# Head attention with chunks of a routed FFN: the routing chain of three batches one step later, and another order of the score halves in a pair's first step

## The chip, the cores and the metric

One core of a Trainium2 chip runs the whole program in one launch. The metric is device time in microseconds (us), as the median over runs on the chip; the profile is one execution taken by the hardware profiler. The engines are TensorE (PE for its matmuls, PEld for its weight loads), VectorE (DVE), ScalarE (ACT), GpSimd (POOL) and SyncE (SP), which only starts DMAs here.

## The reference, cut to what matters

A residual stream x of 4 batches x 1024 tokens x 128 channels goes through four layers: a linear attention, an FFN with routing, head attention, and the same FFN again. The change lies in the third, and in those pieces of the two FFNs that run between its steps.

```python
x = x + attn_a(_layernorm(x))
x = x + ffn(_layernorm(x))          # FFN 1
x = x + attn_b(_layernorm(x))       # head attention
x = x + ffn(_layernorm(x))          # FFN 2, same weights

def attn_b(x):                      # 16 heads of 64, S = 1024, float32
    q, k, v = x @ q_w[h].T + q_b[h], x @ k_w[h].T + k_b[h], x @ v_w[h].T + v_b[h]
    scores = q @ k.T / sqrt(64)
    attn = softmax(scores, axis=2)  # over the queries, for each key
    return concat_h(attn @ v) @ l_w.T + l_b

def ffn(x):                         # 8 experts, two for each token, capacity 160
    probs = softmax(x @ Wr)
    p, e = top_k(probs, 2)
    pos = cumsum(onehot(e)) - onehot(e)       # a token's place in its expert's queue
    keep = pos < 160
    buf[e, pos] += x * keep                   # scatter to slots
    y = relu(buf[e] @ W1[e] + b1[e]) @ W2[e] + b2[e]
    return sum_k(y[e, pos] * keep * p)        # gather from slots
```

The softmax runs over the queries, so that each key has its own maximum and its own sum, and the sum can be divided out of v.

## The kernel before, in words

**Steps.** Head attention goes through 4 batches x 8 pairs of heads x 8 tiles of 128 keys, 256 steps `g`, 64 a batch (`STEPS`). Below, `s` is the step in its batch, `j` = `g % 8` the step in its pair (`j` = 0 a pair's first step, 7 its last) and `pi` = `g // 8` the pair. Each engine has one loop over `g`: `c_tensor` (L1535) on PE, `c_scalar` on ACT, `c_vector` (L1668) on DVE, `c_sync` (L1711) on SP, `c_gpsimd` on POOL; semaphores tie them.

**One step on PE.** The array is used as quadrants of 64x64 in float32. A matmul reads 64 rows of the array (partitions 0 to 63 or 64 to 127) and writes one half of the partitions of a PSUM bank; two that read the same 64 rows run side by side in the columns. So the rows make two *lanes*: the lower one (partitions 0 to 63) and the upper one. `score_part` (L1126 to 1146) makes one half of a head's scores: two matmuls in one lane, from `k` (tile `kst`) with one half of the queries or from `ks` (`kst2`, the same k with its halves of partitions swapped by a DMA, `k_swap`) with the other. `scores(g, h)` (L1148) issues both halves of a head, half 0 (lower lane) and then half 1 (upper lane); the last matmul raises `c_qk`, for which `score_max` on DVE waits (the pair of banks of that head is read in one go). `context_low` (L1160) and `context_high` (L1169) multiply the probabilities with the scaled v: four parts of two matmuls a step, of which the first two bear these names and the other two stand behind the projection pieces, in `context_part`. Step `g` makes the scores of `g + 2` and the context of `g`. In program order: scores of the first head, `context_low`, `context_high`, scores of the second head, then a piece of projection work and a chunk, if there is one, among the second context parts. The first matmul of each head's scores waits for `c_exp`: ACT must have read the bank's earlier scores.

**A pair's first step.** The context accumulates over a pair's eight key tiles in two banks, and leaves them for `ctxT`: the lower bank by DVE (`ctx_low_vector`, L1201 to 1205), the upper one by ACT (`ctx_high_scalar`). `context_low` and `context_high` of the next pair wait for that (`c_ctx`). There (`last_read`, 31 steps, all pairs but the first) `context_high` stands behind the second head's scores.

**DVE and ACT in a step.** DVE: the maximum of the first head's scores (`score_max`, L1178), the scaling of v (`scale_v`, L1197), the maximum of the second head's, side work (`side_vector`, L1519), and then in steps `j` = 4 and 5 the evacuation of v (`v_evac`, L1122), in step 7 the copy of `ctxT`, in steps 6 and 7 the addition of the output projection (`out_vector`, L1109). ACT: `qk_evac` in steps 1 to 4, the evacuation of the chunk before, and the two exps (`score_exp`, L1187).

**Pieces of projection.** Steps `j` = 0 to 5 carry the next pair's projections, two of k, two of q, two of v; steps 6 and 7 the output projection of the pair before. A piece of `j` < 4 is one whole matmul with 512 or two with 256 columns; the others are four short ones (`whole` = 1 or 4).

**Chunks of the FFNs.** `chunks_of` (L1000) gives single steps of a batch a *chunk* on PE: at `ROUTE_AT[b]` = r the transposes of FFN 2's input for the batch before, two steps ("xr"); at r + 2 the router's logits ("lg"); at r + 6 the positions in the queues ("pos"). At `LN_AT` two layer-norm transposes of the next batch ("ln"), at `SLOTS_AT` three transposes of the slots ("slots"), from `EXPERTS_AT` eight times up, up, down, then three "answers". A chunk's pieces stand in the two lanes: its first halves in the upper lane ahead of the second context parts, its second halves in the lower one behind them; the second halves wait for `g_half`, raised by the last of the first halves.

**What hangs on the chain.** DVE takes the routing from the logits in five pieces (`f_route_vector`, L1435): pieces 0 to 2 in the steps r + 3 to r + 5, pieces 3 and 4 in r + 7 and r + 8. Piece 2 chooses the second expert, piece 4 writes the rows. POOL scatters the tokens to the slots from r + 9 on (`c_scatter`, L1792), two a step, and gathers the answers of an earlier batch, one a step, at `GATHER_AT` (`c_gather`, L1767). `paced` (L1735) ties both to the `c_qk` of the step. SP loads the slots two steps ahead of `SLOTS_AT`, stores the answers when the last one is done, and starts `k_swap` at `j` = 2. The gather's second half follows `norm_gpsimd` of FFN 2's input, which the transposes "xr" wait for.

Of the kernel before, what the change touches and what calls it, by code (L numbers as in the profile page):

```python
# [28 lines left out]
T = S // P  # L29
# [20 lines left out]
def bass_hybrid(nc, x, wv, bv, wg, win, wout, bout, cols_a, wr, w1, b1, w2, b2, wqkv, bqk, bvv, wl, bl, out):  # L50
    with ExitStack() as keep:
# [940 lines left out]
            return slice(h * HD, (h + 1) * HD)  # L992


        ROUTE_AT = [13, 14, 14, 14]
        LN_AT = [36, 9, 9]
        SLOTS_AT = [33, 34, 34]
        EXPERTS_AT = [38, 37, 37]

        def chunks_of(b):  # L1000
            r = ROUTE_AT[b]
            out = {r: ("xr", 0), r + 1: ("xr", 1), r + 2: ("lg", 0), r + 6: ("pos", 0)}
            if b == B - 1:
                return out
            for i in range(2):
                out[LN_AT[b] + i] = ("ln", i)
            for i in range(3):
                out[SLOTS_AT[b] + i] = ("slots", i)
                out[EXPERTS_AT[b] + 3 * E + i] = ("answers", i)
            for e in range(E):  # L1010
                at = EXPERTS_AT[b] + 3 * e
                out[at], out[at + 1], out[at + 2] = ("up", 2 * e), ("up", 2 * e + 1), ("down", e)
# [110 lines left out]
                                    src.rearrange("p b (t c) -> p b t c", c=P),  # L1123
                                    bvv_sb[:, pi % PAIRS, :].unsqueeze(1).unsqueeze(1).to_broadcast([P, 2, 2, P]), ALU.add).then_inc(c_pev, 1)

        def score_part(pe, g, h, half):  # L1126

            pi, j = g // T, g % T
            if half == 0 and j == 0:
                if h == 0:  # L1130
                    pe.wait_ge(c_hi, 4 * (pi + 1))
                if pi == 0:
                    pe.wait_ge(c_first[h], 16)
                else:
                    pe.wait_ge(c_dup[h], 16 * pi)
            if half == 0 and g == T // 2:
                pe.wait_ge(c_second[h], 16)
            if half == 0 and g > 0:
                pe.wait_ge(c_exp, 2 * g + h - 1)
            r, n = rows(half), (h + half) % 2  # L1140
            kk = (kst2 if n else kst)[pi % 2]
            for c in range(2):
                ins = nc.tensor.matmul(bank[rows(c), SC[h][n], :], kk[r, cols(2 * j + c, HD)], qst[pi % 2][r, cols(n, HALF)],  # L1143
                                       start=True, stop=True)
            if half == 1:
                ins.then_inc(c_qk, 1)

        def scores(pe, g, h):  # L1148
            for half in range(2):
                score_part(pe, g, h, half)  # L1150

        def context_part(pe, g, r, n, first):

# [365 lines left out]
        def side_vector(v, step, g):  # L1519
# [7 lines left out]
            if g in NORM_AT:  # L1527
                norm_vector(v, step, *NORM_AT[g])
            r = s - ROUTE_AT[b]
            if 3 <= r < 6:  # L1530
# [4 lines left out]
        def c_tensor(pe):  # L1535
# [4 lines left out]
            for h in range(2):  # L1540
                scores(pe, 0, h)
# [5 lines left out]
            halves = chunks = 0  # L1547
            for g in range(LAST + 1):
                pi, j = g // T, g % T
                pj = pi < NPAIRS - 1 if j < 6 else pi > 0  # L1550
                last_read = j == 0 and pi > 0
                if pj:
                    halves = halves + 1
# [3 lines left out]
                if not last_read:  # L1557
                    context_high(pe, g)
                if g < LAST - 1:
                    scores(pe, g + 2, 1)  # L1560
                if last_read:
                    context_high(pe, g)
                if pj:
# [147 lines left out]
        def c_sync(sp):  # L1711
            first_swap(sp)
            store_slots(sp, 3, 2)
            for g in range(LAST + 1):
# [4 lines left out]
                slots = slice(fb * SLOTS, (fb + 1) * SLOTS)  # L1719
                if s == SLOTS_AT[min(b, B - 2)] - 2:  # L1720
                    if b == 0:
# [14 lines left out]

            hold(p, c_qk, 2 * min(g + 3, LAST + 1) - 1 + h)

        GATHER_AT = [3, 4, 6, 7, 8, 9, 10, 11, 14, 15, 16, 17, 18, 19, 20, 21]

        def first_gather(p, fb):

# [24 lines left out]
        def c_gather(p, step, b, ks):  # L1767
# [8 lines left out]
            for k in ks:  # L1776
                for t in range(T):
# [3 lines left out]
                    if b < B:  # L1781
                        if c == 2 and b < B - 1:
                            norm_gpsimd(p, step, "c", b + 1)
                        if c == T:
                            norm_gpsimd(p, step, "f", b)
                        paced(p, b * STEPS + GATHER_AT[c])
                    nc.gpsimd.indirect_dma_start(out=yg[:, k, t, :], out_offset=None, in_=yslots[:, :],  # L1787
# [4 lines left out]
        def c_scatter(p, b):  # L1792
            hold(p, g_idx, b + 1)
            for k in range(2):
                for t in range(T):
                    c = k * T + t
                    paced(p, b * STEPS + ROUTE_AT[b] + 9 + c // 2, c % 2)
                    nc.gpsimd.indirect_dma_start(out=xslots[:, :], out_offset=bass.IndirectOffsetOnAxis(ap=row_s[:, k, t:t + 1], axis=0),  # L1798
# [430 lines left out]
```

## Time and profile before

| | |
|---|---|
| median of three runs | 1488.27 us (1485.62 to 1490.62) |
| profiled execution | 1484.62 us, span 1482.9 us |
| PE (matmuls) busy | 1437.2 us, 97% of the span |
| DVE busy | 1046.2 us, 71% |
| ACT busy | 920.4 us, 62% |
| POOL busy | 350.1 us, 24% |

Busy PE is the time in which at least one matmul runs, so that an idle lane beside a busy one isn't seen in it. PE's granted clock is at full speed in all 40 slices of the span. Head attention reaches from 222 us to 1401 us.

### The profile page before, as it was taken

Reading aid. Unit: us, or ns where it says so; the run is one execution under the profiler, and the core shown is the slowest. Engines: PE = TensorE matmul, PEld = TensorE weight load, DVE = VectorE, ACT = ScalarE, POOL = GpSimd, SP = SyncE. Lnnn points to the kernel's source line nnn. Section 1 sums busy time; section 2 is a strip of 40 time slices with the busy share of each in tenths; the row PEclk is TensorE's granted clock in tenths of the full one; section 3 lists DMA queues with packets and bytes.
Section 4 is the critical chain, followed back from the end, with each engine's and each line's share of the span. In section 5 each row is a group of like instructions: output and inputs, shape, how many; then the busy total and the mean of one; then the engine's idle time right before and its main releaser. Section 6 shows DMA issues by size and latency. Waiting matters only on the chain.

```text
span 1482.9 us, 43323 instructions
## 1 busy us (share of the span) xinstructions
PE 1437.2 (97%) x18402; PEld 1037.6 (70%) x18402; DVE 1046.2 (71%) x2050; ACT 920.4 (62%) x1727; POOL 350.1 (24%) x468
## 2 busy tenths in 40 slices
PE   7999799999999999999999999999999999999996
PEld 6988774766666676667777766677777665677486
DVE  6885048888676687876676887776766877787754
ACT  5764566666666666566666666666666666666553
POOL 4165614215210025240000152300000323000055
PEclk9999999999999999999999999999999999999999
DMA  7501221001110011111000111110011111101002
GB/s 224 196 19 56 70 62 40 20 25 43 31 29 18 16 38 29 29 39 29 16 16 16 37 27 29 35 34 16 17 30 36 29 29 35 34 16 30 2 19 58
DMA packets 44464, 58.29 MB, mean 39 GB/s; under 512 B 8232, under 2 KB 32657, under 8 KB 44145
## 3 DMA queue, kind: packets, MB, share of 16 engines
q1 hardware_dynamic: 35120, 38.27, 9.4%
q0 software_dynamic: 9152, 17.26, 4.3%
q8 instruction: 146, 2.39, 0.7%
q14 instruction: 46, 0.37, 0.1%
HBM read 22.14 MB, written 19.32 MB: 28 GB/s over the span
## 4 chain that ended last, share of the span: by engine, by line
PE 89%; DVE 5%; ACT 3%; another core or an unknown queue 1%; issue 1%; DMA 0%; DVEq 0%; ACTq 0%
PE bank L1143 30%; PE bank L1156 29%; PE bank L1064 6%; PE bank L1069 4%; PE bank L1078 4%; PE bank L435 3%; PE bank L407 3%; PE bank L1296 2%; PE bank L1292 2%; PE bank L1254 1%; ACT hT L529 1%; DVE nmx L1178 1%; PE bank L812 1%; PE bank L816 1%
## 5 line engine op out<-in xcount | busy, mean ns | idle before, releaser
L1187 ACT ACTIVATE prob<-bank,nmx 128x1024 f32<-128x1024 f32 x512 | 570.8, 1115 | 415.6 <-DVE nmx L1178 403.9
L1178 DVE TENSOR_REDUCE nmx<-bank 128x1 f32<-128x1024 f32 x512 | 626.2, 1223 | 212.3 <-PE bank L1143 192.6
L1156 PE MATMUL bank<-prob,vsc 64*64 64x512 f32 x4096 | 654.5, 590 | 0.7 <-DVE ctxT L1205 0.6
L1143 PE MATMUL bank<-q,k 64*64 64x512 f32 x2048 | 527.4, 591 | 3.0 <-ACT prob L1187 1.9
L1143 PE MATMUL bank<-q,ks 64*64 64x512 f32 x2048 | 526.1, 590 | 0.2 <-ACT prob L1187 0.2
L1156 PEld LDWEIGHTS bank<-prob,vsc 64*64 64x64 f32 x4096 | 239.9, 133 | 115.1 <-issue 42.5
L1064 PE MATMUL bank<-xT,wqkv_sb 64*64 64x256 f32 (+1 forms) x1536 | 222.9, 439 | 0.0
L1787 POOL DMA_INDIRECT yg<-yslots,row_ring x64 | 65.2, 1019 | 606.1 <-PE bank L1143 578.4
L1143 PEld LDWEIGHTS bank<-q,ks 64*64 64x64 f32 x2048 | 139.0, 133 | 63.2 <-issue 17.1
L1143 PEld LDWEIGHTS bank<-q,k 64*64 64x64 f32 x2048 | 134.9, 133 | 46.5 <-issue 11.2
L1064 PEld LDWEIGHTS bank<-xT,wqkv_sb 64*64 64x64 f32 x1536 | 101.4, 133 | 70.3 <-issue 21.4
L1069 PEld LDWEIGHTS bank<-wqkv_sb,xT 64*64 64x64 f32 x1984 | 106.3, 133 | 33.1 <-issue 13.1
L1078 PEld LDWEIGHTS bank<-wl_sb,ctxT 64*64 64x64 f32 x1984 | 105.6, 133 | 30.3 <-issue 12.9
L1078 PE MATMUL bank<-wl_sb,ctxT 64*64 64x128 f32 x1984 | 117.2, 270 | 0.0
L1069 PE MATMUL bank<-wqkv_sb,xT 64*64 64x128 f32 x1984 | 115.2, 270 | 0.0
L1187 ACT ACTIVATION_READ_ACCUMULATOR prob<-bank,nmx 128x1 f32 x512 | 98.8, 193 | 0.0
L1798 POOL DMA_INDIRECT xslots<-xhat_r,row_s x64 | 63.0, 985 | 138.5 <-PE bank L1143 115.0
L1197 DVE TENSOR_TENSOR vsc<-v,zinv 128x128 f32<-128x128 f32 x256 | 78.0, 305 | 8.8
L1122 DVE TENSOR_TENSOR v<-bank,bvv_sb 128x512 f32<-128x512 f32 x64 | 44.2, 691 | 46.0 <-PE bank L1069 45.9
L529 ACT ACTIVATE hT<-bank,b_sb 128x160 f32<-128x160 f32 x160 | 49.9, 401 | 36.2 <-PE bank L407 23.0
L1292 PE MATMUL bank<-xsT,w_sb 64*64 64x160 f32 x768 | 68.2, 296 | 0.0
L1109 DVE TENSOR_TENSOR xres<-bank,xres 128x512 f32<-128x512 f32 x64 | 44.1, 689 | 30.0 <-PE bank L1078 27.9
(282 smaller groups left out, 1666.7 us busy)
## 6 DMA issues: line engine op xcount, KB each, us to landing
ks<-k SPq DMA_DIRECT2D x62, 256.0 KB
yslots<-slots_sb SPq DMA_DIRECT2D x7, 640.0 KB, 3.6
slots_sb<-xslots SPq DMA_DIRECT2D x5, 640.0 KB, 4.6
xslots<-xhat_r POOLq DMA_DIRECT2D x5, 512.0 KB, 7.1
yslots<-xhat_r POOLq DMA_DIRECT2D x5, 512.0 KB, 12.2
w_sb<-in_w SPq DMA_DIRECT2D x1, 2048.0 KB, 8.9
wqkv_sb<-in_wqkv SPq DMA_DIRECT2D x1, 2048.0 KB, 19.1
xslots<-xhat_r,row_s POOLq DMA_INDIRECT x112
```

Of the source, the lines that this page charges most:

```text
L529: ins = nc.scalar.activation(hT[:, e % 2, c, :], bank[:, 2 + 2 * (e % 2) + c // 2, cols(c % 2, CAP)], ACT.Relu, bias=b1_sb[:, e * HC + c:e ...
L1064: ins = nc.tensor.matmul(bank[rows(h), PJ[0] + t, 0:n], wqkv_sb[rows(r), row, c + h * HD:c + (h + 1) * HD], xT_c[rows(r), k % 2 * HALF + t ...
L1069: ins = nc.tensor.matmul(bank[rows(h), bk, cols(i)], xT_c[rows(r), cols(8 * (k - 4) + 2 * t + h, HD)], wqkv_sb[rows(r), row, WV:WV + P], s ...
L1078: ins = nc.tensor.matmul(bank[rows(h), bk, cols(i)], ctxT[pi % 2][rows(r), cols(8 * k + 2 * t + h, HD)], wl_sb[rows(r), pi % PAIRS, :], st ...
L1143: ins = nc.tensor.matmul(bank[rows(c), SC[h][n], :], kk[r, cols(2 * j + c, HD)], qst[pi % 2][r, cols(n, HALF)], start=True, stop=True)
L1156: ins = nc.tensor.matmul(bank[rows(h), CX[n], :], vsc[s][rows(r), rows(h)], prob[g % 3][h][rows(r), cols(n, HALF)], start=(j == 0 and firs ...
L1178: nc.vector.tensor_reduce(nmx[:, 2 * s + h:2 * s + h + 1], bank[:, SC[h][0]:SC[h][0] + 2, :], mybir.AxisListType.XY, ALU.max, negate=True) ...
L1187: nc.scalar.activation(prob[g % 3][h][:].rearrange("p (n c) -> p n c", c=HALF), bank[:, SC[h][0]:SC[h][0] + 2, :], ACT.Exp, bias=nmx[:, 2 ...
L1197: nc.vector.tensor_tensor(vsc[s][:].rearrange("p (h c) -> p h c", c=HD), vst[pi % 2][:, j, :].rearrange("p (h c) -> p h c", c=HD), zinv[:, ...
L1292: ins = nc.tensor.matmul(bank[rows(h), bk, cols(q, CAP)], w1_sb[rows(r), e, cols(4 * (i % 2) + 2 * q + h, HD)], xsT[rows(r), cols(e, CAP)] ...
L1787: nc.gpsimd.indirect_dma_start(out=yg[:, k, t, :], out_offset=None, in_=yslots[:, :], in_offset=bass.IndirectOffsetOnAxis(ap=row_ring[:, f ...
L1798: nc.gpsimd.indirect_dma_start(out=xslots[:, :], out_offset=bass.IndirectOffsetOnAxis(ap=row_s[:, k, t:t + 1], axis=0), in_=xhat_r[:, t, : ...
```

## The change

The routing chain of batches 1 to 3 ("xr", "xr", "lg", "pos", and with it the routing pieces of DVE and the scatters) stands one step later (`ROUTE_AT` 14 to 15). The layer-norm transposes of two batches go from steps 9 and 10 to 11 and 12, the slots of two batches from 34 to 35, their experts and answers from 37 to 38. The second half of the gathers moves along by one step (`GATHER_AT`, its last eight entries). And in the 31 steps with `last_read` the second head's two score halves are issued in the other order, half 1 (upper lane, k) ahead of half 0 (lower lane, ks); the waits stand on the half that is issued first, the signal on the one issued last. `context_low`, the part ahead of them, is in the lower lane.

```diff
--- before.py
+++ after.py
@@ -992,10 +992,10 @@
             return slice(h * HD, (h + 1) * HD)
 
 
-        ROUTE_AT = [13, 14, 14, 14]
-        LN_AT = [36, 9, 9]
-        SLOTS_AT = [33, 34, 34]
-        EXPERTS_AT = [38, 37, 37]
+        ROUTE_AT = [13, 15, 15, 15]
+        LN_AT = [36, 11, 11]
+        SLOTS_AT = [33, 35, 35]
+        EXPERTS_AT = [38, 38, 38]
 
         def chunks_of(b):
             r = ROUTE_AT[b]
@@ -1123,31 +1123,31 @@
                                     src.rearrange("p b (t c) -> p b t c", c=P),
                                     bvv_sb[:, pi % PAIRS, :].unsqueeze(1).unsqueeze(1).to_broadcast([P, 2, 2, P]), ALU.add).then_inc(c_pev, 1)
 
-        def score_part(pe, g, h, half):
+        def score_part(pe, g, h, half, first, last):
 
             pi, j = g // T, g % T
-            if half == 0 and j == 0:
+            if first and j == 0:
                 if h == 0:
                     pe.wait_ge(c_hi, 4 * (pi + 1))
                 if pi == 0:
                     pe.wait_ge(c_first[h], 16)
                 else:
                     pe.wait_ge(c_dup[h], 16 * pi)
-            if half == 0 and g == T // 2:
+            if first and g == T // 2:
                 pe.wait_ge(c_second[h], 16)
-            if half == 0 and g > 0:
+            if first and g > 0:
                 pe.wait_ge(c_exp, 2 * g + h - 1)
             r, n = rows(half), (h + half) % 2
             kk = (kst2 if n else kst)[pi % 2]
             for c in range(2):
                 ins = nc.tensor.matmul(bank[rows(c), SC[h][n], :], kk[r, cols(2 * j + c, HD)], qst[pi % 2][r, cols(n, HALF)],
                                        start=True, stop=True)
-            if half == 1:
+            if last:
                 ins.then_inc(c_qk, 1)
 
-        def scores(pe, g, h):
-            for half in range(2):
-                score_part(pe, g, h, half)
+        def scores(pe, g, h, halves=(0, 1)):
+            for half in halves:
+                score_part(pe, g, h, half, half == halves[0], half == halves[1])
 
         def context_part(pe, g, r, n, first):
 
@@ -1557,7 +1557,7 @@
                 if not last_read:
                     context_high(pe, g)
                 if g < LAST - 1:
-                    scores(pe, g + 2, 1)
+                    scores(pe, g + 2, 1, (1, 0) if last_read else (0, 1))
                 if last_read:
                     context_high(pe, g)
                 if pj:
@@ -1736,7 +1736,7 @@
 
             hold(p, c_qk, 2 * min(g + 3, LAST + 1) - 1 + h)
 
-        GATHER_AT = [3, 4, 6, 7, 8, 9, 10, 11, 14, 15, 16, 17, 18, 19, 20, 21]
+        GATHER_AT = [3, 4, 6, 7, 8, 9, 10, 11, 15, 16, 17, 18, 19, 20, 21, 22]
 
         def first_gather(p, fb):
 
```

## Rows read from the trace of the kernel before

**Rows 1.** The page, part 4: the chain that ended last, by engine.

```profile
PE 89%; DVE 5%; ACT 3%; another core or an unknown queue 1%; issue 1%; DMA 0%; DVEq 0%; ACTq 0%
```

**Rows 2.** Four steps: length; busy PE, PEld, DVE, ACT, POOL (instructions); clock; DMA share, GB/s.

```profile
605.18:609.48 4.30, 4.30 (x52) 3.00 (x47) 3.08 (x7) 3.08 (x6) 0.91 (x2) 1.00 0.35 78
631.75:636.48 4.73, 4.73 (x63) 2.69 (x59) 4.09 (x7) 3.17 (x6) 2.66 (x3) 1.00 0.10 31
704.55:709.38 4.83, 4.83 (x68) 3.31 (x63) 3.97 (x7) 2.81 (x7) 0.00 (x0) 1.00 0.01 3
709.38:714.22 4.84, 4.84 (x64) 3.33 (x58) 3.07 (x5) 3.47 (x8) 0.00 (x0) 1.00 0.00 0
```

**Rows 3.** Timeline of PE, one pair's first step: start, duration, instruction out<-in, count.

```profile
632.55 0.60 PE L1143 MATMUL bank<-q,ks 64*64 64x512 f32 x2
632.64 1.08 PE L1156 MATMUL bank<-prob,vsc 64*64 64x512 f32 x4
633.13 0.65 PE L1143 MATMUL bank<-q,k 64*64 64x512 f32 x2
633.55 0.60 PE L1143 MATMUL bank<-q,ks 64*64 64x512 f32 x2
```

**Rows 4.** The same timeline of weight loads and ACT; in brackets idle time and its releaser.

```profile
633.12 0.14 PEld L1143 LDWEIGHTS bank<-q,ks 64*64 64x64 f32 x2 [0.29 <-ACT prob L1187]
...
632.88 0.19 ACT L1187 ACTIVATION_READ_ACCUMULATOR prob<-bank,nmx 128x1 f32 x1
```

**Rows 5.** Stretches of eleven first steps without a chunk: sum and mean.

```profile
sum 50.69, PE 50.68 PEld 29.36 DVE 45.99 ACT 34.59 POOL 16.27; mean PE 4.61 PEld 2.67 DVE 4.18 ACT 3.14 POOL 1.48
```

**Rows 6.** Stretches as in rows 2: logit steps of batch 1 and of batch 0.

```profile
594.81:600.86 6.05, 5.77 (x119) 3.85 (x114) 3.76 (x6) 4.00 (x8) 1.26 (x2) 1.00 0.09 24
287.85:293.19 5.34, 5.34 (x141) 4.06 (x136) 4.00 (x6) 3.34 (x7) 0.00 (x0) 1.00 0.00 0
```

**Rows 7.** Timelines of weight loads and POOL in batch 1's logit step.

```profile
599.91 0.14 PEld L1276 LDWEIGHTS bank<-wr_sb,xT_r 64*64 64x64 f32 x2 [1.16 <-PE bank L1276]
...
598.45 1.00 POOL L1787 DMA_INDIRECT yg<-yslots,row_ring  x1 [3.37 <-PE bank L1143]
```

**Rows 8.** Stretches: transposes in a last step, in a middle step, beside a gather.

```profile
589.88:594.81 4.93, 4.93 (x106) 3.90 (x102) 3.76 (x6) 2.91 (x6) 0.81 (x2) 1.00 0.07 18
...
567.20:571.96 4.76, 4.76 (x83) 2.68 (x78) 3.18 (x6) 3.18 (x7) 0.78 (x1) 1.00 0.44 108
562.21:567.20 4.99, 4.99 (x76) 2.11 (x70) 3.40 (x7) 3.17 (x6) 1.43 (x2) 1.00 0.08 21
```

**Rows 9.** Timeline of DVE behind batch 1's logits, 613.5 to 637.

```profile
614.10 0.21 DVE L1457 SCALAR_TENSOR_TENSOR pr<-oh,pr 128x64 f32<-128x64 f32 x1
...
615.77 1.22 DVE L1178 TENSOR_REDUCE nmx<-bank 128x1 f32<-128x1024 f32 x1
...
619.29 0.69 DVE L1122 TENSOR_TENSOR v<-bank,bvv_sb 128x512 f32<-128x512 f32 x1 [0.76 <-PE bank L1069]
...
627.44 0.28 DVE L1470 TENSOR_REDUCE rowf<-oh_row 128x16 f32<-128x128 f32 x1
...
628.41 0.68 DVE L1109 TENSOR_TENSOR xres<-bank,xres 128x512 f32<-128x512 f32 x1
...
631.90 0.69 DVE L1205 COPY ctxT<-bank 128x512 f32<-128x512 f32 x1
```

**Rows 10.** Stretch of the first step of batch 2's second pair.

```profile
858.89:864.70 5.81, 5.17 (x59) 2.69 (x54) 5.60 (x11) 3.62 (x6) 3.10 (x3) 1.00 0.10 27
```

**Rows 11.** Timeline of DVE ahead of and in that step.

```profile
857.13 1.78 DVE L1197 TENSOR_TENSOR vsc<-v,zinv 128x128 f32<-128x128 f32 x1
...
859.97 0.67 DVE L1205 COPY ctxT<-bank 128x512 f32<-128x512 f32 x1
```

**Rows 12.** Stretches of the routing chain, from its first transposes: batches 0 and 1.

```profile
278.18:333.07 54.89, 54.89 (x842) 37.11 (x838) 46.88 (x95) 33.57 (x58) 5.97 (x6) 1.00 0.07 17
580.57:636.48 55.91, 55.63 (x847) 37.54 (x843) 45.10 (x87) 33.72 (x58) 18.77 (x22) 1.00 0.10 25
```

## The prediction, written before the changed kernel was run

> **What bounds the kernel now.** I read the page's chain of what ended last first: it is PE for 89% of the span, DVE for 5% and ACT for 3% [rows 1]. So a microsecond counts only where TensorE's own order or one of its waits is changed. The change lies wholly in head attention, 256 steps between 222 and 1401 us. There I cut single steps out of the trace, from one step's first score matmul to the next one's. A plain step, with nothing but attention in it, lasts 4.30 us; the first step of a pair of heads 4.73; a first step that also carries an expert chunk ("up") 4.83, and the step behind it, with the same kind of chunk but not a pair's first, 4.84 [rows 2]. So a pair's first step loses time only where no chunk lengthens it.
>
> Inside that first step the reader should follow the two 64-row halves of the array as two lanes [rows 3]. The second head's score parts read ks in the lower lane and k in the upper lane. Code and program order have ks first, yet k starts at 633.13 and ks at 633.55: **the upper lane does not wait for the lower one**. The upper lane had begun its last pass of the first head at 632.55; a pass takes 0.43, so it was free at 632.98 and lost only 0.15. What held it is in the weight loads: the load of ks carries the wait, and was released by ACT's exp, whose last instruction ended at 632.88 + 0.19 = 633.07 [rows 4].
>
> **The score order, part by part.** The change issues k before ks in 31 first steps. It removes and adds no instruction; the wait on the exp moves from ks to k, at the same place in PE's order. Queued behind it, as before, are the rest of the scores, the second context part and the projection pieces; the exp itself comes no sooner. k can therefore start no sooner than 633.13, and ks still waits for the first context part in its own lane. The signal to DVE now stands on the lower part, which was the later one anyway. Most that could be won: the eleven plain first steps last 50.69 together [rows 5], 3.4 more than eleven of 4.30. If the new order upset the prefetch of weights, I bound the loss by one load without cover, the 0.05 by which the first pass at 633.13 outlasts a later one (0.65 against 0.60), 31 x 0.05 = 1.5. I take **0**, because the rows show k ahead of ks already; ends -3.4 and +1.5.
>
> Here the Trainium skill speaks for the change: "TensorE: Matmul & The Clock Gate", Part 3, "The mechanism", has matmuls start and end strictly in program order. The trace disagrees on the start (633.13 before 633.55). What that rule would give is the first rival.
>
> **The routing chain.** In batches 1 to 3 it moves one step later, so other pieces of work fall beside each other.
>
> (a) *Logits.* They leave the pair's first step. There the step lasts 6.05 (the other two such steps 6.06 and 6.09); in batch 0, where they stand in a pair's last step, 5.34 [rows 6]: 0.71 between them. The surplus is a wait of the second halves for the signal that the first halves are done: weight loads idle for 1.16 until 599.91, while POOL issues a gather from 598.45 to 599.45 [rows 7]. In a first step one context part (two passes, 0.86) stands between the upper lane's scores, which pace the gather, and the logits; in the new place, the pair's second step, they follow the scores directly. So I place the signal near the start of the gather, no longer inside it; the second context part's short wait behind the many small loads stays. I take -0.5 x 3 = **-1.5**; ends 0 and -2.1 (0.71 x 3).
>
> (b) *Second transposes of routing.* They move from a pair's last step, 4.93, into its first. Transposes beside one whole projection piece cost 4.76 - 4.30 = 0.46; beside four short ones 4.93 - 4.30 = 0.6 [rows 8]. I take -0.15 x 3 = **-0.45**; a gather in that step may hold its signal too: the like case, the layer-norm chunk at 562.21, lasted 4.99 instead of 4.76, so ends are +0.7 and -0.5.
>
> (c) *DVE, choice of the second expert.* It took 614.10 to 615.77 = 1.67, and the next score maximum waited for it. Its new step has the evacuation of v behind it as well, 0.69, until now behind an idle stretch of 0.76 [rows 9]. So the next maximum comes up to 0.69 later. After an ordinary maximum the exp has some slack, and the lower lane's lead over the upper one takes up a part; I take +0.2 x 3 = **+0.6**; ends 0 and +2.1.
>
> (d) *DVE, last routing piece.* 627.44 to 628.41 = 0.97. It lands ahead of the copy of ctxT at 631.90 [rows 9], and the next pair's first context part waits for exactly that copy: 632.64 in [rows 3] is the copy's end plus the signal, with no slack. Behind this wait on PE stands the whole rest of the step. The trace has one such delay: in the step at 858.89 the copy started only at 859.97, because the scaling of v before it ran 1.78 instead of 0.29, 1.5 late; the step lasted 5.81 [rows 10, 11], 1.2 more than the eleven's mean of 4.61. Per microsecond that is 0.8. But of the 0.97 the upper lane already loses 0.2 (0.15 and the slow first pass) and the lower 0.43 (4.73 - 4.30), which the new wait swallows: the lower adds about 0.5, the upper 0.35. I take +0.4 x 3 = **+1.2**; ends 0 and +2.4 (0.8 x 3).
>
> (e) *The rest.* Layer-norm chunks of two batches go from a pair's second and third step to its fourth and fifth: one more beside four short pieces (+0.15), the other beside the same gather as before. Slots and experts move by one step, one transposing chunk more beside four short pieces, but the last answers now lie in a pair's first step, whose loss they hide. Together **+0.2**, ends -0.8 and +1.0. POOL's later gathers and scatters move along by one step, SP's load of the slots and store of the answers too; each keeps its two steps (8.6 us) to its reader, and none is moved past another on its queue except the swap of k, which waits for other work. I cost them at nothing.
>
> Sum: 0 - 1.5 - 0.45 + 0.6 + 1.2 + 0.2 = +0.05 us. Against the profiled execution (1484.62, span 1482.9) that is 1484.7. Its run lies 3.65 under the median of the three, 1488.27, so the median I expect is **1488.3**. A check: the stretch of the routing chain lasts 55.91 in batch 1 and 54.89 in batch 0, where neither logits nor last DVE piece lie in a bad step [rows 12]; so the whole chain can hardly yield more than about 1 us a batch.
>
> **Rivals.**
> 1. *Matmuls start in program order after all*, and k at 633.13 is a special case. Then every plain first step gets rid of its loss: -3.4, 1484.9. Against it: [rows 3, 4]. It decides if k in the new trace starts before the exp has ended, which its own wait forbids. Chance 0.07. It would be within the bound of no change as well.
> 2. *Faster.* The routing stretches come down to the first batch's, 3 x 1.02 = 3.1, since DVE has slack that I do not see, and the first steps lose their surplus of 3.4: 1488.3 - 6.5 = 1481.8. For it: batch 0 runs the same chain without the loss. Against it: DVE is nearly full where the pieces land. Chance 0.11.
> 3. *Slower.* The last routing piece ahead of the copy of ctxT stalls both lanes at the full 0.8 a batch, with v's evacuation 0.69 in full, and logits stay tied to the gather (no gain): 3 x 1.5 = 4.5, plus the upper ends of (b) and (e), 1.7: +6.2, 1494.5. It decides where the copy ends more than 0.4 after the lower lane's scores of the first head. For it: the step at 858.89. Against it: the losses overlap, since both lanes already wait there. Chance 0.08.
>
> **How the numbers follow.** The forecast, that gains and losses cancel, has 0.74. A run cannot tell less than about 0.3% (4.5 us) from no change. Same gets 0.74 + 0.07 = 0.81, faster 0.11, slower 0.08. The bounds of the terms do not all fall one way at once; half of their spread and 1.5 us for the median give 1484.0 to 1492.5, which leaves out most of rivals 2 and 3.
>
> **What would show it.** Score order: in the eleven plain first steps k starts right behind the exp as now and the steps keep 4.4 to 4.8. (a) Logit steps near 5.5 and no wait of 1.2 on their own signal. (c) A score maximum 0.5 to 0.7 late behind v's evacuation, and a gap before the following scores. (d) In the fourth pair's first step of batches 1 to 3 the first context part starts 0.8 to 1.0 late, released by the copy of ctxT, and the step lasts 5.0 to 5.4. The prediction is wrong if k starts well before the time given here and the plain first steps fall to 4.30, or if steps outside the named ones change by more than 0.2.

## The result, and the profile after

| | before | after |
|---|---|---|
| median of 20 runs each | 1487.72 us (1481.88 to 1491.34) | 1491.24 us (1488.23 to 1494.59) |
| profiled execution | 1484.62, span 1482.9 | 1493.54, span 1490.3 |
| head attention in it, from step 0 to step 253 | 222.55 to 1391.86: 1169.31 | 226.84 to 1398.98: 1172.14 |

The ratio after to before is 1.0028, with a 95% interval of 1.0017 to 1.0038: the change costs 2.5 to 5.7 us. The time lies in the range that was given (1484.0 to 1492.5), and under the bound of 0.3%, but the forecast was no change, and the loss is there.

The two profiles differ by more than that, 7.4 us of span, and a reader must first take away what is not the change's. 4.29 us of it lie ahead of head attention, in code that both kernels share. In the eleven kernels of the next section head attention starts between 225.1 and 227.6; the profile of before, at 222.55, was an early one. Behind the stage lie 0.3. Head attention itself is 2.83 us longer, and from here on only its steps are compared.

The chain of what ended last has kept its shape (page, part 4; compare [rows 1]):

```profile
PE 89%; DVE 5%; ACT 3%; issue 1%; another core or an unknown queue 1%; DMA 0%; DVEq 0%; ACTq 0%
```

Steps of batch 1 and their likes, cut as in [rows 2, 6, 8, 10 and 12]: length, then busy time of PE, PEld, DVE, ACT, POOL, clock, DMA share, GB/s. In order: the two layer-norm steps (11 and 12 now), the routing's two transposing steps (15 and 16), the logits of batch 1 and of batch 2 (17), the step with the positions (21) and the one behind it, the fourth pair's first step (24), batch 2's second pair's first step, and the stretch that answers to the second of [rows 12].

```profile
575.14:580.62 5.48, 4.99 (x77) 2.21 (x73) 4.27 (x17) 3.98 (x7) 1.53 (x3) 1.00 0.21 65
580.62:585.62 5.00, 5.00 (x102) 3.02 (x98) 2.81 (x4) 2.95 (x5) 3.99 (x14) 1.00 0.06 11
594.24:599.13 4.89, 4.89 (x104) 3.69 (x100) 3.75 (x6) 2.98 (x5) 1.02 (x1) 1.00 0.02 3
599.13:603.89 4.76, 4.76 (x86) 3.44 (x82) 3.86 (x6) 3.43 (x7) 0.94 (x2) 1.00 0.06 16
603.89:610.10 6.21, 5.77 (x115) 3.87 (x110) 2.81 (x4) 4.07 (x8) 1.15 (x2) 1.00 0.10 24
907.81:913.30 5.49, 5.49 (x115) 3.54 (x108) 2.81 (x4) 4.00 (x8) 1.01 (x1) 1.00 0.06 15
623.24:628.28 5.04, 5.04 (x102) 2.95 (x97) 4.80 (x13) 2.41 (x4) 1.36 (x2) 1.00 0.07 16
628.28:632.71 4.43, 4.43 (x62) 2.72 (x60) 3.92 (x9) 2.72 (x5) 0.76 (x1) 1.00 0.06 19
637.07:642.26 5.19, 4.89 (x62) 2.09 (x58) 4.81 (x13) 3.14 (x6) 1.69 (x2) 1.00 0.05 16
864.42:870.34 5.92, 5.28 (x61) 2.80 (x57) 5.69 (x11) 3.64 (x6) 3.11 (x3) 1.00 0.11 26
585.62:642.26 56.64, 55.90 (x838) 38.04 (x834) 45.24 (x86) 33.59 (x59) 14.38 (x16) 1.00 0.09 22
```

Three of these lines are worth a stop. The first layer-norm step now has idle PE (4.99 busy of 5.48); in its old place it lasted 4.99 [rows 8]. The logits still last 6.21 in batch 1 (6.23 in batch 3), but 5.49 in batch 2, with the same instructions. And the fourth pair's first step went from 4.73 [rows 2] to 5.19.

Where PE waited, in the weight loads and on POOL (start, duration, instruction; in brackets the idle time ahead of it and its releaser). First the layer-norm step:

```profile
578.57 0.14 PEld L1156 LDWEIGHTS bank<-prob,vsc 64*64 64x64 f32 x2 [0.24 <-issue]
580.09 0.14 PEld L1064 LDWEIGHTS bank<-xT,wqkv_sb 64*64 64x64 f32 x2 [1.37 <-remote]
...
578.77 1.00 POOL L1787 DMA_INDIRECT yg<-yslots,row_ring  x1 [3.30 <-PE bank L1143]
```

Then the logit step of batch 1, and that of batch 2:

```profile
609.14 0.14 PEld L1276 LDWEIGHTS bank<-wr_sb,xT_r 64*64 64x64 f32 x2 [1.32 <-PE bank L1276]
...
607.76 1.00 POOL L1787 DMA_INDIRECT yg<-yslots,row_ring  x1 [3.72 <-PE bank L1143]
...
912.40 0.15 PEld L1276 LDWEIGHTS bank<-wr_sb,xT_r 64*64 64x64 f32 x2 [0.28 <-issue]
...
911.80 1.01 POOL L1787 DMA_INDIRECT yg<-yslots,row_ring  x1 [4.13 <-PE bank L1143]
```

All three steps have a gather. I took the end of the last matmul of the first halves and the event of the semaphore `g_half` behind it from the trace (in the layer-norm steps that matmul is the projection piece in the lower lane, whose own signal, ahead of `g_half` in the order of issue, left 0.02 behind its end). Batch 1's logits: the matmul ends 0.04 behind the gather's start, the signal is 1.30 late; batch 3: 0.02 behind, 1.33 late; batch 2: 0.02 behind, and the signal left at once (0.02). The layer-norm steps: the matmul ends 0.03 and 0.15 ahead of the gather's start, the signal is 1.31 and 1.43 late. The meeting is no accident: in each of these steps the gather starts 0.86 to 0.88 behind the end of the matmul that signals the second head's scores, for which POOL waits, and the first halves of layer norm end 0.85 and 0.71 behind that end, those of the logits 0.88 to 0.90. That is a reading of coincidences so far; the experiments make it a cause. One thing stays open: batch 2's logits stood at the same distance as batch 3's, and were not held.

### The profile page after: what moved, and what is told of

It reads as the page before. It is cut to its first block, busy times and chain, and to the rows that moved or that the text cites. A ratio compares the mean times of both kernels' runs of the same rounds, so it can differ in the third digit from the quotient of the medians.

```text
span 1490.3 us, 43304 instructions
## 1 busy us (share of the span) xinstructions
PE 1440.1 (97%) x18394; PEld 1035.6 (69%) x18394; DVE 1046.7 (70%) x2050; ACT 920.2 (62%) x1727; POOL 350.6 (24%) x468
## 4 chain that ended last, share of the span: by engine, by line
PE 89%; DVE 5%; ACT 3%; issue 1%; another core or an unknown queue 1%; DMA 0%; DVEq 0%; ACTq 0%
PE bank L1143 29%; PE bank L1156 29%; PE bank L1064 6%; PE bank L1069 4%; PE bank L1078 3%; PE bank L435 3%; PE bank L407 3%; PE bank L1296 2%; PE bank L1292 2%; PE bank L1254 1%; DVE nmx L1178 1%; ACT hT L529 1%; PE bank L812 1%; PE bank L816 1%
## 5 line engine op out<-in xcount | busy, mean ns | idle before, releaser
L1064 PE MATMUL bank<-xT,wqkv_sb 64*64 64x256 f32 (+1 forms) x1528 | 218.9, 440 | 1.1 <-remote 1.1
L1064 PEld LDWEIGHTS bank<-xT,wqkv_sb 64*64 64x64 f32 x1528 | 96.4, 133 | 72.1 <-issue 25.3
L435 PE MATMUL bank<-hT,w_sb 128*128 128x160 f32 x320 | 53.9, 313 | 14.5 <-ACT hT L529 10.6
```

The costliest lines, as they stand in the source:

```text
L435: ins = nc.tensor.matmul(bank[:, 6 + e % 2, 0:CAP], w2_sb[:, e, c, :], hT[:, e % 2, c, :], start=(c == 0), stop=(c == HC - 1))
L1064: ins = nc.tensor.matmul(bank[rows(h), PJ[0] + t, 0:n], wqkv_sb[rows(r), row, c + h * HD:c + (h + 1) * HD], xT_c[rows(r), k % 2 * HALF + t ...
```

## The experiments

| kernel | ratio to before (95%) | head attention | against before |
|---|---|---|---|
| after | 1.0028 (1.0017 to 1.0038) | 1172.14 | +2.83 |
| score order alone | 0.9995 (0.9979 to 1.0012) | 1169.20 | -0.12 |
| chain alone | 1.0026 (1.0015 to 1.0038) | 1172.93 | +3.61 |
| after, layer norm back | 1.0009 (0.9997 to 1.0020) | 1170.97 | +1.65 |
| after, other gather steps | 0.9986 (0.9971 to 1.0001) | 1169.73 | +0.41 |
| after, later gather | one time, 1491.52 | 1170.57 | +1.25 |
| after, copy first | 1.0015 (0.9998 to 1.0032) | 1171.47 | +2.15 |
| after, copy first and gathers away | 0.9992 (0.9975 to 1.0009) | 1167.85 | -1.46 |
| before, no gather at the logits | 0.9987 (0.9971 to 1.0003) | 1167.53 | -1.79 |
| before, longer choice on DVE | one time, 1491.6 | 1170.60 | +1.28 |
| before, bias in eight, later gather | 0.9984 (0.9973 to 0.9995) | 1167.28 | -2.04 |
| before, bias in eight | 0.9979 (0.9967 to 0.9991) | 1166.58 | -2.74 |

Head attention is the stretch from the first score matmul of step 0 to that of step 253. A time of the whole program scatters by some 10 us between runs; single steps mostly repeat within 0.05 us where nothing touches them. So the steps carry the argument; the ratios agree with them within their intervals in all kernels but one (other gather steps, where +0.41 would be 1.0003).

**The two halves of the change.** The score order alone on the kernel before:

```diff
... (score_part and scores as in the change)
-                    scores(pe, g + 2, 1)
+                    scores(pe, g + 2, 1, (1, 0) if last_read else (0, 1))
```

> Kernel before with the new order of the score halves alone. Theory (the halves start when their lane is free, in either order): the eleven plain first steps stay at 50.7 us together within 0.5, head attention from its first to its last full step stays within 0.5 of before, ratio 1.000. Rival (the order is what costs: weights of the second half are prefetched worse in 31 steps): the first steps lengthen by 0.05 to 0.1 each, 1.5 to 3 us in all. Rival (the order pays by a program-ordered start): the eleven fall towards 47.3.

And the chain alone, with the old order:

```diff
-        ROUTE_AT = [13, 14, 14, 14]
-        LN_AT = [36, 9, 9]
-        SLOTS_AT = [33, 34, 34]
-        EXPERTS_AT = [38, 37, 37]
+        ROUTE_AT = [13, 15, 15, 15]
+        LN_AT = [36, 11, 11]
+        SLOTS_AT = [33, 35, 35]
+        EXPERTS_AT = [38, 38, 38]
...
-        GATHER_AT = [3, 4, 6, 7, 8, 9, 10, 11, 14, 15, 16, 17, 18, 19, 20, 21]
+        GATHER_AT = [3, 4, 6, 7, 8, 9, 10, 11, 15, 16, 17, 18, 19, 20, 21, 22]
```

> Kernel before with the moved chunks and gathers alone, old score order. Theory (the whole loss in head attention is the chain's): head attention 2.8 us longer than before within 0.4, layer-norm steps 5.5 and 5.6, logit steps near 6.2 in batches 1 and 3, the fourth pair's first step 5.19 in batches 1 to 3; ratio 1.002. Rival (the order costs): about half of the 2.8.

The order wins nothing: -0.12 in all, the eleven plain first steps (windows view, their sum) at 50.43 against 50.69 [rows 5]. One of them, at 1233.95 in before, fell by 0.38 (5.10 to 4.72): there a signal of the projection had been 0.82 late beside an indirect DMA of POOL. The other ten rose by some 0.1 together. The chain alone carries the whole loss; its step lengths are those of after within 0.1 but for two of batch 0, 43 and 62 (+0.22, -0.11). These two go with the order, not with the chain: all kernels with the old order have 5.59 or 5.60 and 4.77 there, all with the new one 5.38 and 4.88. In step 43 too a signal of first halves falls beside the start of a gather; it leaves 0.36 late with the old order and 0.02 with the new. So the order does move single steps, by such meetings, but not by what it was made for. The rest of the 0.79 between chain alone and after is spread in pieces under 0.08. Weight loads and ACT in the kernel with the order alone, in the step that answers to [rows 3, 4]:

```profile
636.20 0.14 PEld L1143 LDWEIGHTS bank<-q,k 64*64 64x64 f32 x2 [0.28 <-ACT prob L1187]
636.64 0.14 PEld L1143 LDWEIGHTS bank<-q,ks 64*64 64x64 f32 x2 [0.24 <-issue]
...
635.96 0.19 ACT L1187 ACTIVATION_READ_ACCUMULATOR prob<-bank,nmx 128x1 f32 x1
```

The step starts at 634.83. The load of k carries the wait now, is released by the exp at the same distance, and k comes 1.37 behind the step's start, ks 1.81. Before it was 1.38 and 1.80.

**Layer norm.** Kernel after, with `LN_AT` as before:

```diff
-        LN_AT = [36, 11, 11]
+        LN_AT = [36, 9, 9]
```

> Kernel after, with the layer-norm transposes of batches 1 and 2 back in steps 9 and 10. Theory (at step 11 the signal of the first halves falls into the start of a gather on POOL, and is held about 1.3 us, against 0.7 at step 9): head attention 1.7 us shorter than after, that is 1.1 over before; the layer-norm steps return to 4.99 and 4.93. Rival (the lost time belongs to the logits and DVE's routing pieces, and layer norm only moves it): below 0.8 of 2.8.

Head attention was 1.17 shorter than after, not 1.7. Steps 8 to 12 of the two batches did win 1.71 together: steps 11 and 12 are plain again (4.30, 4.31), and the first layer-norm step of batch 2 came back to 4.92. That of batch 1 lasted 5.25 instead of 4.99 (step 8 ahead of it 4.61 instead of 4.77): there the gathers come in a bunch behind POOL's norm, and beside `g_half` (0.64 late, as before) the signal of the first scores was 0.23 late. But steps 13 to 18 gave back 0.33 (step 15 lasted 5.00 instead of 4.89 in both batches), and the rest went in small pieces. So the theory holds for the steps it speaks of, and for two thirds of the whole; why step 15 lengthened is open.

**Other gather steps.** Kernel after, no gather in steps 11 and 17:

```diff
-        GATHER_AT = [3, 4, 6, 7, 8, 9, 10, 11, 15, 16, 17, 18, 19, 20, 21, 22]
+        GATHER_AT = [3, 4, 5, 6, 7, 8, 9, 10, 15, 16, 18, 19, 20, 21, 22, 23]
```

> Kernel after with another table of gather steps: none in the first layer-norm step (11) nor in the logit step (17), all others in steps of their neighbourhood. Theory (a gather that POOL starts in the same tenths of a microsecond holds TensorE's signals): layer-norm steps 4.8 instead of 5.48 and 5.60, logit steps 5.3 to 5.5 in all three batches instead of 6.20, 5.48, 6.23; head attention 2.9 us shorter than after, so level with before within 0.5. Rival 1 (many small weight loads and the second context part's wait make the logit step long): it stays near 6.2. Rival 2 (the layer-norm step waits for its input or for the evacuation of q by ACT): it stays at 5.5.

The layer-norm step and the logit step of batch 1 (windows view):

```profile
576.74:581.50 4.76, 4.76 (x76) 2.37 (x72) 3.98 (x16) 3.46 (x6) 0.34 (x1) 1.00 0.31 87
604.54:610.02 5.48, 5.48 (x113) 3.96 (x109) 2.82 (x4) 4.03 (x8) 0.15 (x1) 1.00 0.06 15
```

All three logit steps last 5.48, both layer-norm steps 4.76, with no idle PE. Both rivals are out: the input, the evacuation of q, the number of small loads and the second context part are what they were. Head attention falls by 2.41 against after and not 2.9, because the bunch of gathers in step 9 of batch 1 is one longer now, and that one holds the signal of the first scores for 1.55: the step went from 4.50 to 5.19.

**The same gather, later.** The strongest doubt left was that a gather costs time wherever it is in the step, by its traffic for instance.

```diff
... (a tile idle, 128 x 8, is added)
                         paced(p, b * STEPS + GATHER_AT[c])
+                        if GATHER_AT[c] == ROUTE_AT[b] + 2:
+                            step.then(nc.gpsimd.tensor_scalar(idle[:], bl_sb[:, 0:T], 1.5, None, ALU.add))
```

> Kernel after, with one small operation on POOL (128 x 8, about 0.25 us, on a tile that nothing reads) ahead of the gather in the logit steps of batches 1 to 3, so that the gather starts about 0.35 us later in the same step. Theory (the signal is held only if it comes due in the gather's first microsecond; in batch 2 of after it came 0.1 us ahead of the gather and the step lasted 5.48): all three logit steps last 5.48 within 0.1, though the gather is in each. Rival (a gather anywhere in the step, its traffic for instance, costs the 0.7): 6.2 in batches 1 and 3 as in after.

Batch 1's logit step, POOL's timeline and then the step's length:

```profile
607.80 0.24 POOL L1789 TENSOR_SCALAR idle<-bl_sb 128x8 f32<-128x8 f32 x1 [3.08 <-PE bank L1144]
608.81 1.09 POOL L1790 DMA_INDIRECT yg<-yslots,row_ring  x1 [0.77 <-POOL idle L1789]
```

```profile
604.57:610.06 5.49, 5.49 (x114) 3.97 (x108) 2.81 (x4) 4.04 (x8) 1.48 (x3) 1.00 0.06 15
```

The gather starts 4.24 behind the step's start instead of 3.87, so 0.37 later, and is still in the step; the logits last 5.48 in all batches, where after had 6.21 and 6.23 in two of them. The first halves now end 0.33 to 0.34 ahead of the gather's start, and their signal leaves after 0.02. So it is the meeting that costs, not the gather. What was expected named batch 2 of after as 0.1 ahead of the gather; it was 0.02 behind, as batch 3 was, so the distance alone does not tell which signal is held.

**The copy of ctxT.** Kernel after, with the order on DVE changed in the one step where both fall together:

```diff
+                late = j == T - 1 and g % STEPS - ROUTE_AT[g // STEPS] == 8
+                if not late:
-                side_vector(v, step, g)
+                    side_vector(v, step, g)
...
                 if j == T - 1:
                     ctx_low_vector(v, pi)
+                if late:
+                    side_vector(v, step, g)
```

> Kernel after, with DVE's last routing piece behind the copy of ctxT instead of ahead of it in the step where both fall together (batches 1 to 3, step 23). Theory (the copy is late by the piece's 0.97): the next first steps fall from 5.19 to 4.73 in all three batches, 1.4 us in all, and the output addition behind the piece hides it. Rival (the piece moves the same delay to the next score maximum): they stay near 5.2, or the step behind them lengthens by as much.

First the timeline of DVE and of the weight loads in after, then that of DVE in this kernel and the length of its first step:

```profile
637.07 0.28 DVE L1470 TENSOR_REDUCE rowf<-oh_row 128x16 f32<-128x128 f32 x1
...
638.03 0.68 DVE L1205 COPY ctxT<-bank 128x512 f32<-128x512 f32 x1
...
638.77 0.14 PEld L1156 LDWEIGHTS bank<-prob,vsc 64*64 64x64 f32 x2 [1.19 <-DVE ctxT L1205]
```

```profile
637.72 0.69 DVE L1205 COPY ctxT<-bank 128x512 f32<-128x512 f32 x1
638.33 0.28 DVE L1470 TENSOR_REDUCE rowf<-oh_row 128x16 f32<-128x128 f32 x1
...
639.89 1.22 DVE L1178 TENSOR_REDUCE nmx<-bank 128x1 f32<-128x1024 f32 x1
```

```profile
637.57:642.46 4.89, 4.89 (x62) 2.59 (x55) 4.72 (x13) 2.90 (x5) 1.80 (x2) 1.00 0.06 17
```

The step fell from 5.19 to 4.89 in all three batches, not to 4.73, and the step behind it rose from 4.30 to 4.35. The copy's delay is shown as the cause of 0.30; the other 0.16, and the 0.05, are the rival's: in the new order the piece stands ahead of the score maximum, which begins 2.32 behind the step's start, with DVE busy without a break from the copy on; before it was 1.68 (633.43 against 631.75). The exp behind that maximum ends at 642.41, and the weight load that opens the next step, at 642.46, is released by it.

**The choice beside v's evacuation.** Kernel before, with an operation of the size of that evacuation behind the choice of the second expert:

```diff
... (a tile dump, 128 x 512, is added)
+            if r == 5 and b > 0:
+                step.then(nc.vector.tensor_tensor(dump[:], wl_sb[:, 0:4, :], wl_sb[:, 4:8, :], ALU.add))
```

> Kernel before, with one DVE operation on constants (128 x 512, written to a tile that nothing reads, about 0.5 to 0.7 us, the size of v's evacuation) behind the choice of the second expert in batches 1 to 3. Theory (in after the choice and v's evacuation stand in one step, and the next score maximum is late by the evacuation): the three steps from 19 on lengthen by 0.3 to 0.4 together in each batch, 1 us in all. Rival (that surplus of after comes from the place of the positions chunk, not from DVE): no change, below 0.1 a batch.

```profile
618.39 0.69 DVE L1534 TENSOR_TENSOR dump<-wl_sb 128x512 f32<-128x512 f32 x1
```

The step behind it went from 4.65 to 5.07, 5.06 and 5.07: 0.42 for 0.69 on DVE. In after the steps 19 to 23 are longer by 0.38, 0.42 and 0.37, and the maximum behind the choice and the evacuation begins 2.38 behind its step's start (625.62 against 623.24) instead of 1.77 (615.77 against 614.00), 0.61 later. The DVE delay is enough to account for that term; that it is the whole of it was not shown by taking it away.

**The parts together, and without the change.** After with the copy first and without the gathers that met a signal:

```diff
-        GATHER_AT = [3, 4, 6, 7, 8, 9, 10, 11, 15, 16, 17, 18, 19, 20, 21, 22]
+        GATHER_AT = [3, 4, 6, 7, 8, 9, 10, 12, 15, 16, 18, 19, 20, 21, 22, 23]
```

> Kernel after, with the copy of ctxT ahead of the last routing piece, no gather in the first layer-norm step and none in the logit step, and the first half of the gathers otherwise where it was (last one in step 12). Sum of the parts measured: layer norm -0.72 and -0.84, logits -0.72 and -0.75, first steps 3 x -0.46: 4.4 us under after, 1.6 under before. Rival (the parts share a wait, so that their gains don't add): at or above before.

The gains add: 4.29 under after, 1.46 under before, every one in its step (4.76, 5.48, 4.89). The ratio, 0.9992, can't tell that from before. Then the kernel before, with its logits left in a pair's first step:

```diff
-        GATHER_AT = [3, 4, 6, 7, 8, 9, 10, 11, 14, 15, 16, 17, 18, 19, 20, 21]
+        GATHER_AT = [3, 4, 6, 7, 8, 9, 10, 11, 14, 15, 17, 18, 19, 20, 21, 22]
```

> Kernel before, with one edit of the gather table: none in the logit step of batches 1 to 3 (step 16), the later ones one step later. Theory (gather against signal, whatever step the logits stand in): logit steps fall from 6.05, 6.06, 6.09 to 5.4 within 0.1, 2 us in all; then the moved chain can't beat before, and the place in a pair's first step was not what made them long. Rival (the pair's first step itself makes logits long): they stay near 6.

Its logit steps last 5.48, 5.49 and 5.48, the same as in a pair's second step without a gather. The place in the pair was not what made logits long.

**A better kernel.** [Rows 10, 11] show another meeting, of POOL's addition of the bias with DVE's scaling of v. Cut in eight, on top of the last kernel, and with the later gather of above, now in the first layer-norm step:

```diff
... (the later gather, as above, at LN_AT)
-                nc.gpsimd.tensor_tensor(xb, xb, bl_sb[:].unsqueeze(1).to_broadcast([P, T, P]), ALU.add).then_inc(n_bias, 1)
+                for t in range(T):
+                    ins = nc.gpsimd.tensor_tensor(xb[:, t, :], xb[:, t, :], bl_sb[:], ALU.add)
+                ins.then_inc(n_bias, 1)
```

> Kernel before without a gather in the logit steps, with the gather of the first layer-norm step 0.35 us later, and with POOL's addition of the bias (one operation of 2.4 us) cut into eight. Sum of the parts: logits -1.8 as measured; layer norm 4.99 and 4.93 to 4.76: -0.4; the first step at 858.89, where that addition kept DVE's scaling of v at 1.78 instead of 0.29, 5.81 to 4.8: -1.0. Head attention 3.2 under before, ratio 0.998. Rival (eight short additions stop DVE as often as one long one did): the first step stays above 5.5.

The cut gave 0.69 in the step at 858.89 (5.81 to 5.12, where 4.8 was expected): the weight loads waited 0.38 for the copy of ctxT instead of 1.53, but the gathers follow POOL's addition without a pause, and one of them now starts beside the projection's signal, which was 1.07 late. The later gather only moved meetings: batch 1's step 9 went from 4.99 to 5.32, batch 2's step 10 from 4.76 to 5.51, and head attention fell by 2.04, not 3.2. Without it, so with this diff alone on top of the kernel without a gather at the logits:

> Kernel before without a gather in the logit steps and with the bias addition in eight, without the later gather of the kernel tried ahead of this (which let it collide in the next step: 4.76 to 5.51). Sum of what was measured there: logits -1.75, step at 858.89 -0.70, its likes in batches 0 and 1 -0.45 and -0.17; layer norm steps 4.99 and 4.93 within 0.2. Head attention 3.0 under before, ratio 0.998. Rival (the shorter addition moves the gathers behind it onto another signal): a step among 9 and 10 of batch 1 or 2 lengthens by 0.3 to 0.8.

The timelines of POOL and DVE at that step, beside [rows 11], and its length, beside [rows 10]:

```profile
859.95 3.42 POOL L1434 TENSOR_TENSOR xres<-xres,bl_sb 128x128 f32<-128x128 f32 x8
...
860.68 0.29 DVE L1197 TENSOR_TENSOR vsc<-v,zinv 128x128 f32<-128x128 f32 x1
```

```profile
862.44:867.54 5.10, 4.87 (x58) 2.32 (x54) 4.59 (x9) 3.80 (x7) 4.03 (x6) 1.00 0.14 32
```

The scaling takes 0.29 again, beside POOL's addition, and POOL pays (3.42 for 2.36). The Trainium skill, "SBUF — State Buffer", section "SBUF: two separate sides", says that a GpSimd operation that reads SBUF and a DVE operation with two SBUF inputs share a pair of ports, which the one that starts first has for its whole instruction while the other blocks; both traces agree: the scaling of 1.78 ended at 858.91, POOL's one long addition at 858.77, and between short ones DVE got its turn. Head attention is 2.74 under before, where 3.0 were expected: in step 8 of batch 1 the projection's signal was held 0.81 beside a gather, and the step lasted 4.98, where about 4.6 was counted on. The ratio is 0.9979, interval 0.9967 to 0.9991, so this kernel is faster than before by 0.1 to 0.3%.

## Why the prediction came out as it did

Worked out from the starts of the steps in both traces, batches 1 to 3 (the score order from its own kernel):

| term | predicted | measured |
|---|---|---|
| score order | 0 (-3.4 to +1.5) | -0.12 |
| (a), (b) steps 13 to 18 | -1.95 | -0.12 - 0.80 + 0.02 = -0.90 |
| (c) steps 19 to 23 | +0.6 | +0.38 + 0.42 + 0.37 = +1.17 |
| (d) steps 24, 25 | +1.2 | +0.46 + 0.46 + 0.10 = +1.02 |
| (e) layer norm, steps 8 to 12 | part of +0.2 | +0.91 + 1.00 = +1.91 |
| (e) all other steps | part of +0.2 | -0.37 (rest of after's +2.83) |

The time fell inside the stated range, but the sum did not hold: +0.05 was put, and head attention grew by 2.83. Half of the spread and 1.5 for the median give 1483.4 to 1493.7 by the prediction's own bounds (-6.8 and +7.7), not 1484.0 to 1492.5; 1491.24 lies in either. A range more than 8 us wide held a result whose largest term was not foreseen, and that is in part luck.

**Score order: right**, for the reason given. The bound of 3.4 was never to be had by an order, since the exp paces k in either. The rival of program-ordered starts falls: undoing what they would have cost won nothing. It rested on the Trainium skill, "TensorE: Matmul & The Clock Gate", Part 3, "The mechanism", which has matmuls start strictly in program order; the trace of before disagrees (633.13 before 633.55, [rows 3]).

**(a) Logits: the step that failed first.** "So I place the signal near the start of the gather, no longer inside it" was right to within 0.05 us, and the conclusion wrong: a signal that near can be held for 1.3. Batch 2 got its gain at the same distance (0.02) at which batch 3 did not, in all four kernels with that gather, and no run shows why; batches 1 and 3 lost 0.15 more. The premise that the difference between batches 0 and 1 [rows 6] was due to the pair's first step is refuted by the kernel before without that gather (5.48 in the first step; 0.57 of the 0.71 was the gather's). The transposes, (b), brought 0.28, 0.24 and 0.12, 0.64 in all against 0.45.

**(c) Choice of the second expert: too small by half.** The lead of the lower lane took up less than I gave it: 0.42 of 0.69 came through.

**(d) Last routing piece: right**, 4.73 to 5.19 where 5.0 to 5.4 was said. The copy starts 0.96 behind the step's start (638.03 against 637.07) instead of 0.15 (631.90 against 631.75, [rows 9]), so it is 0.81 late, in the 0.8 to 1.0 that was named. In batch 3 the step stood at 5.10 before, for a reason of its own, so only 0.10 came on top.

**(e) Layer norm: the largest error**, 1.91 where a share of 0.2 was put, and outside the bound of +1.0. Of it 1.16 is the first chunk's step (5.48 and 5.60 instead of 4.99 and 4.93) and 0.5 the second's (5.01 instead of 4.76 in both batches, where +0.15 was put; 4.77 without the gather one step earlier). Most of the rest is step 9 of batch 1, which lasted 4.50 without its chunk, not 4.30. I wrote "the other beside the same gather as before", and took a gather's price from [rows 8], 4.99 against 4.76. It isn't a price but a case: at step 9 the signal was held 0.64 and 0.76 us, at step 11, met by the gather at the same distance (0.03 and 0.15), 1.31 and 1.43. The prediction named this hazard for the transposes and costed it at 0.23 a step; it had the rows to see 1.2 for the logits [rows 7], and didn't ask for each moved chunk where its signal meets the gather's start, though both distances from the scores' signal stood in the trace of before.

One step that no term named changed by more than the 0.2 of the prediction's own sign, 43 of batch 0 (5.60 to 5.38), by the score order.

The rival on the slow side held one of the two causes, logits tied to the gather, and priced them at no gain, about as they came (+0.15, -0.58, +0.14 in the three steps); it lacked layer norm. With (a) at nothing and (e) at 1.9 the sum would have been -0.45 + 0.6 + 1.2 + 1.9 = +3.25, near the +2.83 of after and the +3.61 of the chain alone.

**The median.** The profiled execution of before was put 3.65 under the median, as a run's scatter; the further profiles, with head attention starting 2.6 to 5.0 later than in that one, place most of it ahead of the stage that is changed.

## What to carry to other kernels

When work moves in a schedule, list the signals that move with it and what starts beside each at its new place; here a signal within 0.2 us of a gather's start cost up to 0.84 us of a step, more than the chunk of transposes that raised it (0.46). Read a surplus in one step as a question (which wait, released by whom, beside what) before using it as the price of a place. And where the total scatters by 10 us, cut the trace into steps: a dozen step lengths told where the loss lay, of which 20 runs told only the size.

## What the runs showed of the hardware

A signal that TensorE raises beside the start of a gather on POOL can arrive late. The signals of first halves (`g_half`) did so by 0.6 to 1.5 us in most cases in which the matmul ended between 0.2 ahead of the gather's start and 0.3 behind it (fences above, [rows 7]), and in after other signals still by 0.4 to 0.7 where it ended 0.7 to 0.95 behind; otherwise 0.02 to 0.2 is usual. Where gathers follow one another at 1.3 to 1.5 us, signals of the projection were held too whose matmul ended 0.26 and 0.41 ahead of one (0.81 and 1.04 late, in the last kernel).

The signals of first halves that were held by more than 0.3 left at one of two times in all kernels, about 0.6 or 1.3 to 1.5 behind the gather's start: in batch 1's layer-norm step, both times due 0.03 ahead of it, 0.61 (before, step 9) and 1.27 (after, step 11). Some in the same stretch were not held: batch 2's logits in after (due 0.02 behind the start, 0.02 late) and step 46 of batch 0 (0.2 behind, 0.02 late). What on POOL holds them, what chooses between the two times, and what lets some pass is not shown by any run.

Matmuls of different row halves start out of program order, but their signals leave in order: in [rows 3] k started 0.42 ahead of ks, the last matmul of k, which carries the signal, ended at 634.21, that of ks at 634.58, and the signal came at 634.63. With the order changed (k 1.37 and ks 1.81 behind the step's start, against 1.38 and 1.80) nothing was won.
